# Rotary projections computed once, with the halves exchanged between partitions on ScalarE

**Profile.** The page is one execution under the profiler, slowest core; times in us unless marked ns, Lnnn a source line. Parts: engine busy times, 40 slices in busy tenths (PEclk is TensorE's granted clock), DMA queues, the critical chain, the costliest instruction groups (busy, mean ns, idle before and its releaser), DMA issues.

```text
span 3103.6 us, 52491 instructions
## 1 busy us (share of the span) xinstructions
PE 2941.8 (95%) x17796; PEld 1613.8 (52%) x17797; DVE 2458.6 (79%) x2826; ACT 1281.5 (41%) x1476; POOL 2284.1 (74%) x1065
## 2 busy tenths in 40 slices
PE   7965799997999999999999999999999999999997
PEld 4422355553555555555555555555555555555553
DVE  6575677776888887888888888888788888888883
ACT  2321222221444444445544444544445544444442
POOL 2145000000899999999999999999999999999997
PEclk9988899998999999999999999999999999999999
DMA  6779655456111101010101011010101010101100
GB/s 249 305 251 319 214 170 170 170 176 229 58 45 34 59 27 52 27 61 20 61 25 62 18 60 60 22 58 27 55 25 60 20 61 25 61 23 55 45 13 22
DMA packets 134532, 270.99 MB, mean 87 GB/s; under 512 B 13930, under 2 KB 66154, under 8 KB 129779
## 3 DMA queue, kind: packets, MB, share of 16 engines
q1 hardware_dynamic: 121202, 223.44, 20.5%
q10 hardware_dynamic: 5760, 23.07, 2.5%
q0 software_dynamic: 7296, 20.98, 2.1%
HBM read 137.41 MB, written 125.83 MB: 85 GB/s over the span
## 4 chain that ended last, share of the span: by engine, by line
PE 73%; POOL 1%; DVE 1%; issue 0%; ACT 0%; DMA 0%; POOLq 0%; SPq 0%; ACTq 0%; DVEq 0%
PE s_bank L953 28%; PE s_bank L934 24%; PE a_bank L918 8%; PE s_bank L940 8%; PE s_bank L986 4%; PE s_bank L961 2%; POOL sums L1156 1%; DVE maxes L1039 1%; PE s_bank L974 0%; ACT probs L1022 0%; DMA k_hl<-qk_scratch 0%; POOLq L757 0%; DVE acc L1098 0%; DVE s_bank L1060 0%; DVE l_turned L1053 0%
## 5 line engine op out<-in xcount | busy, mean ns | idle before, releaser
L1156 POOL TENSOR_TENSOR sums<-sums,probs 128x1024 f32<-128x1024 f32 x704 | 1785.6, 2536 | 67.3 <-POOL sums L1156 0.9
L1039 DVE TENSOR_REDUCE maxes<-a_bank 128x2 f32<-128x1024 f32 x1024 | 1193.8, 1221 | 108.1 <-PE a_bank L918 106.3
L1022 ACT ACTIVATE probs<-s_bank 128x1024 f32<-128x1024 f32 x1024 | 1050.1, 1027 | 227.2 <-PE s_bank L940 132.1
L953 PE MATMUL s_bank<-probs,v_sb 128*64 128x512 f32 x4096 | 925.1, 594 | 0.3 <-ACT probs L1022 0.3
L934 PE MATMUL s_bank<-q_hl,k_hl 64*128 64x512 f32 x6144 | 899.4, 397 | 2.2 <-ACT probs L1022 2.0
L934 PEld LDWEIGHTS s_bank<-q_hl,k_hl 64*128 64x128 f32 x6144 | 514.3, 185 | 224.8 <-ACT probs L1022 153.6
L953 PEld LDWEIGHTS s_bank<-probs,v_sb 128*64 128x64 f32 x4096 | 286.3, 137 | 508.9 <-issue 478.4
L1026 ACT ACTIVATE o_raw<-s_bank 128x512 f32<-128x512 f32 x64 | 38.3, 598 | 1013.6 <-PE s_bank L953 1013.6
L918 PE MATMUL a_bank<-k_hl,q_hl 64*128 64x512 f32 x2048 | 417.2, 403 | 17.9 <-DMA k_hl<-qk_scratch 12.5
L940 PE MATMUL s_bank<-row_max,ones_row 64*128 64x512 f32 x2048 | 404.5, 390 | 7.1 <-issue 7.1
L623 PE MATMUL pr_bank<-cT,qk_sb 128*128 128x512 f32 x512 | 265.8, 648 | 75.5 <-DVE by_cos L700 61.6
(11 more groups left out here) (110 smaller groups left out, 2066.8 us busy)
## 6 DMA issues: line engine op xcount, KB each, us to landing
qk_scratch<-hi SPq DMA_DIRECT2D x128, 256.0 KB, 2.3
qk_scratch<-lo SPq DMA_DIRECT2D x128, 256.0 KB, 2.0
q_hl<-qk_scratch SPq DMA_DIRECT2D x64, 512.0 KB, 3.7
k_hl<-qk_scratch SPq DMA_DIRECT2D x16, 2048.0 KB, 7.8
v_scratch<-v_c SPq DMA_DIRECT2D x8, 2048.0 KB, 6.5
v_sb<-v_scratch SPq DMA_DIRECT2D x64, 256.0 KB, 7.7
slot_rows<-zeros ACTq DMA_DIRECT2D x8, 1280.0 KB, 9.4
rows<-slot_rows SPq DMA_DIRECT2D x80, 128.0 KB, 2.3
```

The source lines that it names most:

```text
L953: mm = nc.tensor.matmul(own(c, 0)[DH * u:DH * (u + 1), 0, :], v_sb[w][:, u, s, :], probs[:, 2 * s + u, :], start=(s == 0), stop=(s == KT - 1))
L1022: nc.scalar.activation(probs[:, 2 * s:2 * s + 2, :], own(c, s)[:, :, :], ACT.Exp, scale=SCALE).then_inc(exp_done, 1)
L1039: nc.vector.tensor_reduce(maxes[:, :, s // 4, s % 4:s % 4 + 1], a_bank[s % 2][:, :, :], AX.X, ALU.max).then_inc(max_done, 1)
L1156: nc.gpsimd.tensor_tensor(total[:, :, :], probs[:, 0:2, :] if n == 1 else total[:, :, :], term, ALU.add).then_inc(add_done, 1)
```

**Timings so far.**

- time, median of 3 (range): 3104.86 us (3099.24 to 3106.54)
- profiled execution, its span: 3105.79 us, 3103.6 us
- busy share PE, DVE, ACT, POOL: 95%, 79%, 41%, 74%
- first projection; first transpose of expert rows; first load of attention: 175.1; 358.15; 750.01 us
- 200 to 350 us: DMA share in each 50 us: 0.92, 0.95, 0.90
- 400 to 700 us: DMA share; PE busy in each 50 us: 0.49 to 0.51; 47.99 to 50.00 us
- rows of a tile: median from issue to landing: 2.3 us

**Reference program.**

```python
q = (c_q @ w_up_q.T).reshape(b, s, H, DH).transpose(0, 2, 1, 3)
k = (c_kv @ w_up_k.T).reshape(b, s, H, DH).transpose(0, 2, 1, 3)
...
e, o = (xr[..., 0::2], xr[..., 1::2])
rot = jnp.stack([e * cos - o * sin, e * sin + o * cos], axis=-1).reshape(xr.shape)
...
scores = jnp.einsum('bhqd,bhkd->bhqk', q, k) * scale
attn = jax.nn.softmax(scores, axis=-1)
out = jnp.einsum('bhqk,bhkd->bhqd', attn, v)
...
gu = jnp.einsum('th,ehf->etf', flat, w_gate_up)
gate, up = jnp.split(gu, 2, axis=-1)
gated = jax.nn.silu(gate) * up
expert_out = jnp.einsum('etf,efh->eth', gated, w_down)
```

**Modification.** The even elements of both heads of a pair now lie in partitions 0 to 63, the odd ones in 64 to 127, and each step projects once. ScalarE copies the two halves of the product from PSUM into `turned`, exchanged; GpSimd multiplies that by sines; VectorE multiplies the product by cosines in place in PSUM, adds the sines' part there, and takes `lo` from there. The copy of the experts' result moves from VectorE to ScalarE, the scatters are spread over the first 32 steps, the first rows are loaded one step earlier, the experts' weights are loaded in every third of the 48 steps, and attention loads queries and keys in four parts of 32 partitions.

```diff
@@ every engine
-            turn(0, False)
-            with eng.Fori(1, FIRST // PER) as i:
+            for i in range(FIRST // PER):
                 turn(i, False)
@@ sync
-                if tiles and isinstance(f, int) and f == 0:
+                if isinstance(f, int) and f == -1:
                     for n in range(STAGES):
                         sp.wait_ge(scattered[n], 16 * CHOICES * TILES // STAGES)
-                    load_rows(0, i, j)
-                    load_rows(1, i, j + 1)
+                    load_rows(0, i, j + 1)
+                    load_rows(1, i, j + 2)
@@ tensor
-                    for n in range(2):
-                        need(pe, mul_done, 2 * (s - 1) + n + 1)
-                        nc.tensor.matmul(pr_bank[n][:, :], qk_sb[u][:, 2 * (j % 8 // 4) + n, :],
+                    need(pe, lo_done, s - 1)
+                    nc.tensor.matmul(pr_bank[j % 2][:, :], qk_sb[u][:, j % 8 // 4, :],
@@ scalar
-                if not tiles and (not isinstance(i, int) or i > 0) and j % 2 == 0:
-                    e = PER // 2 * (i - 1) + j // 2
+                if not tiles and s % 3 == 0:
+                    e = s // 3
...
-                    nc.scalar.activation(hi[v][:, :], rot[v][:, :], ACT.Copy).then_inc(hi_done, 1)
+                    nc.scalar.activation(hi[v][:, :], pr_bank[v][:, :], ACT.Copy).then_inc(hi_done, 1)
+                if within(s, STEPS):
+                    act.wait_ge(pr_done, s + 1)
+                    need(act, sin_done, s - 1)
+                    for half in range(2):
+                        to, at = slice(P // 2 * half, P // 2 * (half + 1)), slice(P // 2 * (1 - half), P // 2 * (2 - half))
+                        nc.scalar.activation(turned[j % 2][to, :], pr_bank[j % 2][at, :], ACT.Copy).then_inc(flip_done, 1)
...
+                if tiles and within(f - 3, SLOT_TILES):
+                    act.wait_ge(y_done, f - 2)
+                    need(act, y_kept[(j - 3) % 2], 16 * uses(i, j - 3))
+                    nc.scalar.activation(y[(j - 3) % 2][:, :], y_bank[:, 0:D], ACT.Copy).then_inc(y_set, 1)
@@ vector
-                if within(s, STEPS):
-                    need(dve, rot_done, s - 1)
-                    at = slice(CH * (j % 4), CH * (j % 4 + 1))
-                    for n, (out, table) in enumerate(((by_cos[j % 2], cos_sb), (by_sin[j % 2], sin_sb))):
-                        dve.wait_ge(pr_done, 2 * s + n + 1)
-                        nc.vector.tensor_tensor(out[:, :], pr_bank[n][:, :], table[:, at], ALU.mult).then_inc(mul_done, 1)
+                if within(s - 1, STEPS):
+                    v = (j - 1) % 2
+                    dve.wait_ge(sin_done, s)
+                    dve.wait_ge(cos_done, s)
+                    nc.vector.tensor_tensor(pr_bank[v][:, :], pr_bank[v][:, :], by_sin[v][:, :], ALU.add).then_inc(rot_done, 1)
+                if tiles and within(f, SLOT_TILES):
+                    dve.wait_ge(xt_done, f + 1)
+                    need(dve, g_done, f - 1)
+                    nc.vector.tensor_copy(rowsT[j % 2][:, :, :], xt_bank[:, 0:D].rearrange("p (k t) -> p k t", t=P)).then_inc(xt_set, 1)
                 if within(s - 1, STEPS):
                     v = (j - 1) % 2
                     dve.wait_ge(hi_done, s)
                     need(dve, stored[v], 32 * (8 * i + (j - 1) // 2))
-                    nc.vector.tensor_tensor(lo[v][:, :], rot[v][:, :], hi[v][:, :], ALU.subtract).then_inc(lo_done, 1)
-                if tiles and within(f, SLOT_TILES):
-                    dve.wait_ge(xt_done, f + 1)
-                    need(dve, g_done, f - 1)
-                    nc.vector.tensor_copy(rowsT[j % 2][:, :, :], xt_bank[:, 0:D].rearrange("p (k t) -> p k t", t=P)).then_inc(xt_set, 1)
+                    nc.vector.tensor_tensor(lo[v][:, :], pr_bank[v][:, :], hi[v][:, :], ALU.subtract).then_inc(lo_done, 1)
                 if within(s, STEPS):
-                    dve.wait_ge(mul_done, 2 * (s + 1))
-                    need(dve, lo_done, s - 1)
-                    need(dve, hi_done, s - 1)
-                    nc.vector.tensor_tensor(rot[j % 2][:, :], by_cos[j % 2][:, :], by_sin[j % 2][:, :], ALU.add).then_inc(rot_done, 1)
+                    at = slice(CH * (j % 4), CH * (j % 4 + 1))
+                    dve.wait_ge(flip_done, 2 * (s + 1))
+                    nc.vector.tensor_tensor(pr_bank[j % 2][:, :], pr_bank[j % 2][:, :], cos_sb[:, at], ALU.mult).then_inc(cos_done, 1)
...
-                if tiles and within(f - 3, SLOT_TILES):
-                    dve.wait_ge(y_done, f - 2)
-                    need(dve, y_kept[(j - 3) % 2], 16 * uses(i, j - 3))
-                    nc.vector.tensor_copy(y[(j - 3) % 2][:, :], y_bank[:, 0:D]).then_inc(y_set, 1)
@@ gpsimd
+            def step(s, i, j, tiles):
+                if not tiles and s < TILES:
+                    n = s // CT - 1
+                    if s % CT == 2 and n >= 0 and n + STAGES < TILES // CT:
+                        pool.wait_ge(scattered[n % STAGES], 16 * CHOICES * CT * (n // STAGES + 1))
+                        load_stage(n + STAGES)
+                    scatter(s)
+                if within(s, STEPS):
+                    at = slice(CH * (j % 4), CH * (j % 4 + 1))
+                    pool.wait_ge(flip_done, 2 * (s + 1))
+                    need(pool, rot_done, s - 1)
+                    nc.gpsimd.tensor_tensor(by_sin[j % 2][:, :], turned[j % 2][:, :], sin_sb[:, at], ALU.mult).then_inc(sin_done, 1)
@@ phase_attention
-                sp.dma_start(q_hl[:, :, at].bitcast(F32), qk_scratch[pair][:, 0:2, at]).then_inc(q_in[n], 16)
+                for to, rows in QUARTERS:
+                    sp.dma_start(q_hl[to, :, at].bitcast(F32), qk_scratch[pair][rows, 0:2, at]).then_inc(q_in[n], 16)
...
-                sp.dma_start(k_hl[w][:, :, :].bitcast(F32), qk_scratch[pair][:, 2:4, :]).then_inc(k_in[w], 16)
+                for to, rows in QUARTERS:
+                    sp.dma_start(k_hl[w][to, :, :].bitcast(F32), qk_scratch[pair][rows, 2:4, :]).then_inc(k_in[w], 16)
```

More of the change, by code:

```diff
@@ L496, in phase_experts @@
         dn_sb = m.sb("dn_sb", [P, E, F // P, D])
-        qk_sb = [m.sb(f"qk_sb{u}", [P, 4, P]) for u in range(2)]
+        qk_sb = [m.sb(f"qk_sb{u}", [P, 2, P]) for u in range(2)]
         ident = m.sb("ident2", [P, P])
@@ L500, in phase_experts @@
         sin_sb = m.sb("sin_sb", [P, S])
-        by_cos = [m.sb(f"by_cos{u}", [P, CH]) for u in range(2)]
+        turned = [m.sb(f"turned{u}", [P, CH]) for u in range(2)]
         by_sin = [m.sb(f"by_sin{u}", [P, CH]) for u in range(2)]
-        rot = [m.sb(f"rot{u}", [P, CH]) for u in range(2)]
         hi = [m.sb(f"hi{u}", [P, CH], F32R) for u in range(2)]
@@ L524, in phase_experts @@
         pr_done = m.sem("pr_done")
-        mul_done = m.sem("mul_done")
+        flip_done = m.sem("flip_done")
+        cos_done = m.sem("cos_done")
+        sin_done = m.sem("sin_done")
         rot_done = m.sem("rot_done")
@@ L581, in step @@
                 f = s - FIRST
-                if tiles and isinstance(f, int) and f == 0:
+                if isinstance(f, int) and f == -1:
                     for n in range(STAGES):
                         sp.wait_ge(scattered[n], 16 * CHOICES * TILES // STAGES)
-                    load_rows(0, i, j)
-                    load_rows(1, i, j + 1)
+                    load_rows(0, i, j + 1)
+                    load_rows(1, i, j + 2)
                 if within(s, STEPS):
                     if j % 8 == 2 and (not isinstance(i, int) or 2 * i + u + 1 < PAIRS):
-                        need(sp, pr_done, 16 * (2 * i + u))
+                        need(sp, pr_done, 8 * (2 * i + u))
                         sp.sem_inc(passed2, 1)
@@ L620, in step @@
                     sequence = (2 * i + u) // (H // 2)
-                    for n in range(2):
-                        need(pe, mul_done, 2 * (s - 1) + n + 1)
-                        nc.tensor.matmul(pr_bank[n][:, :], qk_sb[u][:, 2 * (j % 8 // 4) + n, :],
-                                         cT[:, j % 8 // 4, bass.ds(S * sequence + CH * (j % 4), CH)],
-                                         start=True, stop=True).then_inc(pr_done, 1)
+                    need(pe, lo_done, s - 1)
+                    nc.tensor.matmul(pr_bank[j % 2][:, :], qk_sb[u][:, j % 8 // 4, :],
+                                     cT[:, j % 8 // 4, bass.ds(S * sequence + CH * (j % 4), CH)],
+                                     start=True, stop=True).then_inc(pr_done, 1)
                 if not tiles:
@@ L667, in step @@
                 f = s - FIRST
-                if not tiles and (not isinstance(i, int) or i > 0) and j % 2 == 0:
-                    e = PER // 2 * (i - 1) + j // 2
-                    act.dma_start(gu_sb[:, bass.ds(e, 1), :, :], w_gu[:, bass.ds(e, 1), :, :]).then_inc(experts_in, 16)
-                    act.dma_start(dn_sb[:, bass.ds(e, 1), :, :], w_dn[:, bass.ds(e, 1), :, :]).then_inc(experts_in, 16)
+                if not tiles and s % 3 == 0:
+                    e = s // 3
```

(34 more changed lines are left out.)

**Forecast.** The prediction took new dependence loops to bound the expert steps and first 48 steps, and TensorE the rest of attention. It summed -11 + 21 - 4 + 3 to 9 to 13 us longer: 3116 us, likely between 3080 and 3136.

**After the run.** Slower: a run takes 0.58% more time than it did.

The changed kernel takes 3121.94 us (median of 4, 3118.73 to 3125.62) against 3103.78 us (median of 4, one execution more than in the table before): a ratio of 1.0058, with a 95% interval of 1.0045 to 1.007. The forecast was 3116 us in a range of 3080 to 3136. The profiled execution took 3125.62 us, the longest of the four, so the two traces lie 20.2 us apart (3123.8 against 3103.6) where the medians lie 18.2.

The account below looks back on a forecast made before the run.

Parts of the forecast that it names:

- The expert steps: Last 80 of 128 projection steps: a loop through copy, `lo` and row load takes 4.5 to 4.75 us, saving 11 us.
- The strongest rival: Expert steps: rows land sooner from an emptier queue, saving 55 us, about 3070 us; chance of any faster result 0.27.
- This largest term of the loop: Expert steps: the time from issue of the row load until it has landed, 2.3 to 2.5 us.
- The first 48 steps: Before the expert steps: a loop through in-order ScalarE, about 4.0 us a step, 21 us slower; earlier first rows return 4.
- The scatters: In 32 of the first 48 steps: GpSimd issues two at 1.08 plus 0.3 us, about 4.35 with product and stage loads.
- The start and the rest of attention: Attention: four loads in place of one delay the start some 3 us; the rest, bound by TensorE, stays.

**Why the prediction was right, and where a term was off.**

The main cause of the measured 0.58%: the projection that was taken from TensorE, 0.86 us in each of 80 expert steps or 69 us, was nearly all given back to a new loop (12.0 us were left), while the first 48 steps and attention got longer, by 17.5 and 14.7 us. With that loop cut, by issuing the load of expert rows ahead of the wait for `hi` and `lo`, the changed kernel takes 3074.2 us, 0.9909 of the kernel before, where as it stands it takes 3121.9, 1.0058.

**The expert steps: right.** The forecast took 11 us for them and not 69, because the new order on VectorE puts the copy of the transposed rows ahead of `lo`, and the rows of the next tile but one are loaded only after `lo`: transpose, copy, `lo`, issue, landing and transpose were to take 4.5 to 4.75 us. The trace has 0.47 + 1.02 + 0.69 + 2.49 = 4.67 us, TensorE waits for the rows in front of the transpose, and the stretch is 12.0 us shorter. Two cuts at different places agree: with the load issued early the step falls from 4.65 to 3.98 us, and with `lo` put back ahead of the copy to 4.26 us (3095.1 us in all). The changed kernel's trace is of the slowest of its four executions: in the three other runs that left the expert steps as they are (the exchanged copies first, with and without a third bank, and one load in attention), the step is 4.57 to 4.58 us and the stretch 17 to 18 us shorter than before the change, so the gain is 12 to 18 us. The strongest rival, that the rows land sooner and the step falls to 4.05 us, did not come: the median from issue to landing stayed at 2.3 us. This largest term of the loop, for 128 KB, was read from the profile's page. The Trainium skill, "DMA: Bandwidth & Descriptors", section "Anatomy of one DMA — SWDGE (gpsimd) path", gives a fixed cost of about 2.0 us to a transfer and bytes over 436 GB/s on top, fitted on GpSimd's queue; an estimate by that page of the Trainium skill is 2.3 us for these rows, and the profile's median of 2.3, on SyncE's queue, agrees.

**The first 48 steps: right.** The forecast was 21 us more by a loop through the in-order ScalarE, which makes `hi` of one step before the exchanged copies of the next, less 4 us for rows loaded a step earlier. Measured: 3.94 us a step round that loop; 4.03 against 3.56 on average, 22 us over 47 steps; and the first transpose comes 0.3 us after `hi` of the last of these steps, not 5.2, so 4.9 us back.

The sum is 17.5, as forecast to half a microsecond, and that closeness is luck: the forecast set 204 us for 48 steps against 183 before, and both were too long. The scatters were counted as an addition (4.35 us in 32 steps), but steps with and without them take the same 3.94 us, and only the six with a load of a stage are longer (4.63), so 48 steps at 4.03 make 193 us. And the 183 us run from the first projection to the first transpose (175.1 to 358.15); 48 steps at 3.56 make 171. The two errors, 11 and 12 us, cancel in the difference.

TensorE's granted clock is 0.50 in this stage, that is 1.2 GHz, and the projection takes 2.07 us there where it takes 1.02 in the expert steps. It is not what holds the stage: with the exchanged copies made first and a third PSUM bank the kernel takes 3102.6 us, 19.3 less, at the same clock.

**The start and the rest of attention: mis-sized.** The step that failed is the last of the sum: "Four loads in place of one delay the start of attention by some 3 us; the rest of attention, bound by TensorE, stays." The start lost 6.8 us and the rest 7.9. I had counted the issues alone, about 0.45 us for each of six more, and these came as counted (2.7 us); but the four transfers of the keys also landed later: the chain of waits has 13.17 us for them, where it had 9.11 for one before the change and 10.15 with one load put back. And the rest isn't bound by TensorE alone: GpSimd's additions of 2.4 to 2.5 us follow one another almost without a gap, the end waits for them (16.0 us on the last denominators, against 11.1), and GpSimd's idle time at the turns of the rolled loop grew from 14.5 to 22.1 us. With one load in place of four, the partitions not regrouped by head, the kernel takes 3110.0 us, the idle time is 14.1 us, and the rest of attention 2343.0 us, against 2344.0 in the kernel before.

This isn't chance between executions: the five traces with four-part loads have 2349.8 to 2351.9 us for the rest, 21.1 to 22.1 us of GpSimd's idle time at the turns (idle times of over 1 us) and 15.1 to 16.0 us of TensorE's wait at the end; the two with one load have 2343.0 and 2344.0, 14.0 and 14.5, 10.5 and 11.1.

The Trainium skill, "DMA: Bandwidth & Descriptors", section "Rules for kernel authors", advises against splitting a transfer into two by partition halves: the parts share the engines and serialize, and one transfer of 128 partitions is to be used. These runs bear out the advice at four parts of 32, with 12.0 us between the medians; whether the parts serialized, no run shows.

How the four-part loads lengthen GpSimd's idle time at the turns is open in part. The profile's views name nothing that GpSimd waits for there, but the trace's single DMA packets do point at something: the packets of the queue that the page lists as

```profile
q14 instruction: 127, 1.04, 0.1%
```

which by its name moves program code. It has about one packet of 8 KB in 23 us, yet all 41 idle times of over 1 us at the turns, in the seven traces, end 1.2 to 1.9 us after the end of such a packet. In the kernel before, that packet starts within 1.5 us of GpSimd's going idle; in the four longest idle times of the changed kernel (4.3 to 4.8 us) it starts 2.0 to 2.5 us after. So GpSimd probably waits for the next turn's code, and with four-part loads the code comes later. Why it comes later is not shown: the DMA engines are busier at the same rate (0.15 of their time at 39 GB/s from 1000 to 1500 us, 0.12 at 39 GB/s with one load), but no run separates this from the number of issues.

The terms of the sum, -11, +21 - 4 and +3, thus measured -12.0, +17.5 and +14.7 between the two traces, and the missed 12 us of attention are why the time came out above the 3116 us of the forecast, though inside the range. The four terms add up to 9 us, or 3114; the forecast took the middle of 9 to 13, and nothing in it gives the 13.

**What to carry to other kernels.**

When work is taken from the engine that sets a step, write down every cycle of dependences that comes round once a step, with the in-order queues as links, and take the longest; the gain ends there and not at the next busy engine. Changing the order of two instructions on an engine that has time to spare can close such a cycle, or another one, so check the edges that the edit adds against the buffers as well: making the exchanged copies first cost 32 us until a third bank came with it. A load that depends on nothing in its step belongs ahead of the waits of that step; here that was worth 47.7 us.

**What the runs showed of the hardware that I had not expected.**

- The granted clock of TensorE was 0.50 to 0.53 over the first stage (0.83 to 0.93 before), where it was busy about 25 us of every 50, half the time, with idle stretches between projections; in the expert steps, where it was busy 88% of the time, it was 1.00. The lower clock did not set the step while the projection was off the loop. With the copies first the projection was in the loop, and of the 4.72 us it made up 2.07.
- GpSimd, busy 464 us of 500 in attention (470 before the change), idles for 1.5 to 7.1 us where its rolled loop begins a new turn, and every such idle time ends 1.2 to 1.9 us after a packet of the DMA queue `q14 instruction`. The loads of another queue moved that: the longest is 3.4 us in the two traces with loads in one part, 4.8 to 7.1 in the five with four parts.
- Scatters on GpSimd at 1.0 us each with 0.3 between them fit into the time in which it waits for the exchanged copies: its wait for them is 0.24 us in a step with two scatters and 2.67 without, and the step is the same.
